# The order of the two branches in the masking of attention scores, in a decoder layer on one core

### What does this kernel compute?

```python
scores = jnp.einsum('bhqd,bhkd->bhqk', qn, kn)          # qn, kn: normalised
scores = scores / temp[:, None, None, :]
kk = max(1, S // 4)                                      # 64 of 256
vals, idx = jax.lax.top_k(scores, kk)
w = jax.nn.softmax(vals, axis=-1)
attn = jnp.zeros((B * H * S, S), scores.dtype).at[rows, idx.reshape(-1, kk)].set(w.reshape(-1, kk)).reshape(B, H, S, S)
out = jnp.einsum('bhqk,bhkd->bhqd', attn, v)
```

### Which lines change?

The condition is turned round. The eight plain multiplications form the first block, directly behind the branch; the block for doubtful heads is now the second. `step.n`, the count of semaphore increments that the program keeps while it is built, needs no resetting in the first block any more.

```diff
-                with dve.If(n > 0):
+                with dve.If(n < 1):
+                    for k in range(HS):
+                        keep_above(k)
+                with dve.Else():
                     slow.wait(slow.mark(dve.scalar_tensor_tensor(
                         out=head_bits[:, 0:HS], in0=unsure_n[:, r, 0:HS], scalar=0.0, in1=bit_weights[:],
                         op0=ALU.is_gt, op1=ALU.mult, accum_out=head_bits[:, HS:HS + 1])))
...
                         with dve.Else():
                             step.n = before + k
                             keep_above(k)
-                with dve.Else():
-                    step.n = before
-                    for k in range(HS):
-                        keep_above(k)
                 step.wait(step.n)
                 dve.reciprocal(kept_inv[:, r], kept_sum[:, r]).then_inc(s_inv, 1)
```

### Where does the old version spend its time?

The page is one execution under the profiler, slowest core; times in us unless marked ns, Lnnn a source line. Parts: engine busy times, 40 slices in busy tenths (PEclk is TensorE's granted clock), DMA queues, the critical chain, the costliest instruction groups (busy, mean ns, idle before and its releaser), DMA issues. The chain is left out here.

```text
span 3547.5 us, 60354 instructions
## 1 busy us (share of the span) xinstructions
PE 2941.3 (83%) x16154; PEld 1611.4 (45%) x16154; DVE 2930.3 (83%) x10240; ACT 2137.8 (60%) x5970; POOL 1654.9 (47%) x2285
## 2 busy tenths in 40 slices
PE   6799888878988789888878888789878888878855
PEld 3345444444444345454444444444444444444433
DVE  3889888888888888888888888888888898888882
ACT  2666666655666556566655666567656566566541
POOL 4345445444544455444444454455434455445423
PEclk9899999999999899999998999999999999999977
DMA  5000000000000000000000000000000000000000
GB/s 204 7 16 22 22 23 19 23 5 22 22 22 20 4 22 22 22 23 17 8 22 22 23 19 23 4 23 22 22 20 7 19 22 23 22 19 16 4 16 12
DMA packets 43576, 80.46 MB, mean 23 GB/s; under 512 B 3786, under 2 KB 11978, under 8 KB 43058
## 3 DMA queue, kind: packets, MB, share of 16 engines
q1 hardware_dynamic: 41554, 69.18, 5.8%
q0 software_dynamic: 1504, 5.77, 0.5%
HBM read 58.16 MB, written 16.78 MB: 21 GB/s over the span
## 5 line engine op out<-in xcount | busy, mean ns | idle before, releaser
L517 POOL TENSOR_SCALAR probs<-probs,kept_inv 128x256 f32<-128x256 f32 x1024 | 486.9, 495 | 1077.8 <-DVE kept_inv L1771 1077.8
L1732 DVE SCALAR_TENSOR_TENSOR probs<-scores,threshold,probs 128x256 f32<-128x256 f32 x1006 | 431.0, 492 | 274.9 <-issue 232.7
L1684 DVE TENSOR_SCALAR near<-scores,flip 128x256 int32<-128x256 int32 x1024 | 492.4, 548 | 3.4
L772 ACT ACTIVATE scores<-score_ps,neg_guess 128x256 f32<-128x256 f32 x1024 | 396.8, 484 | 150.7 <-DVE kept_inv L1771 144.5
L807 ACT ACTIVATE probsT<-work_ps 128x512 f32<-128x512 f32 x512 | 294.2, 596 | 312.9 <-PE work_ps L1029 276.3
L1029 PE MATMUL work_ps<-ident,probs 128*128 128x128 f32 x2072 | 333.9, 298 | 165.7 <-POOL probs L517 105.9
L792 ACT ACTIVATE near<-scores 128x256 f32<-128x256 f32 x1024 | 412.4, 419 | 32.2 <-DVE nearest L1700 30.5
L1696 DVE MATCH_REPLACE8 near<-nearest,near 128x256 f32<-128x256 f32 x1024 | 406.7, 407 | 0.0
L1692 DVE MAX8 nearest<-near 128x8 f32<-128x256 f32 x1024 | 358.0, 410 | 6.3 <-DVE near L1684 4.7
L1700 DVE MAX8 nearest<-near 128x8 f32<-128x256 f32 x1024 | 356.9, 409 | 0.0
L484 POOL TENSOR_TENSOR inv_norm<-sumsq,minus_half 128x32 f32<-128x32 f32 x64 | 351.4, 5490 | 5.3
(11 more groups left out here) (171 smaller groups left out, 5498.3 us busy)
## 6 DMA issues: line engine op xcount, KB each, us to landing
x_in<-in_x_dram SPq DMA_DIRECT2D x32, 512.0 KB, 3.7
x_res<-in_x_dram SPq DMA_DIRECT2D x32, 512.0 KB, 4.4
out_dram<-rows SPq DMA_DIRECT2D x32, 512.0 KB, 3.1
c_sb<-in_ctx_dram SPq DMA_DIRECT2D x32, 256.0 KB, 2.7
scores<-in_L_ffn_W_dram SPq DMA_DIRECT2D x6, 1024.0 KB, 5.5
near<-in_L_ffn_W_dram SPq DMA_DIRECT2D x2, 1024.0 KB, 9.4
w_q<-in_L_attn_Wq_dram POOLq DMA_DIRECT2D x1, 1024.0 KB, 9.3
w_k<-in_L_attn_Wk_dram POOLq DMA_DIRECT2D x1, 1024.0 KB, 11.2
```

What stands on the lines that cost most here:

```text
L517: pool.tensor_scalar(probs[:, s % 2, h, j], probs[:, s % 2, h, j], kept_inv[:, s % 2, n:n + 1], 1.0, ALU.mult, ALU.mult).then_inc(s_pr, 1)
L772: last = act.activation(scores[:, s % 2, h, j], score_ps[:, j, h], ACT.Identity, bias=neg_guess[:, t, n:n + 1])
L1684: last = dve.tensor_scalar(near[:, h, j].bitcast(I32), scores[:, r, h, j].bitcast(I32), flip[:, r, n:n + 1].bitcast(I32), None, ALU.bitwis ...
L1732: step.mark(dve.scalar_tensor_tensor(out=probs[:, r, h, j], in0=scores[:, r, h, j], scalar=threshold[:, r, k:k + 1], in1=probs[:, r, h, j] ...
```

### How long did it take before?

| | |
|---|---|
| median of 3 runs | 3552.21 us (3548.09 to 3561.80) |
| the profiled execution | 3549.33 us |
| its span | 3547.5 us |
| TensorE (PE) busy | 2941.3 us, 83% |
| VectorE (DVE) busy | 2930.3 us, 83% |
| ScalarE (ACT) busy | 2137.8 us, 60% |
| GpSimd (POOL) busy | 1654.9 us, 47% |
| mean granted clock of TensorE | 0.931 |

### Faster or slower?

The edit saved 2.7% of the run time.

The changed kernel took 3455.1 us (median of 4 runs, 3452.61 to 3463.03) against 3551.72 us before. The ratio is 0.9729, with a 95% interval of 0.9714 to 0.9743: 97 us less, 2.7%. The span of its profiled execution is 3450.8 us, and the mean granted clock of TensorE is 0.935 (0.931 before), a rise of 0.4% beside a time that fell by 2.7%.

The account below looks back on a forecast made before the run. VectorE, together with TensorE, was taken to bound the kernel, both busy 83% of the span. Of 131 us excess gap time 107 us would be hidden, 70% of that counted: 75 us less, 3477 us, range 3425 to 3537 us.

Parts of the forecast that it names:

- the gaps without a releaser come from the jump to instructions that are not there: Before the multiplications in 95 of 128 maskings: 232.7 us idle, 131 us of it above 1.07 us each, from missing instructions.
- up to 2.9 us of each fetch is hidden: Plain multiplications queued during the jump hide up to 2.9 us per fetch: 8.7 of 10.7 us a pass, 107 of 131.
- the four fetches all start with the jump: At four places of the two-batch loop, the long jump lands on missing instructions; excesses 4.87, 2.2, 2.3 and 1.3 us.
- the entry of 1.07 us stays: Before the multiplications, the least gap, taken for loading the count, comparing and branching, remains about 1.07 us.
- 70% of it reaches the end: Of 107 us hidden on VectorE, 75 us shorten the kernel, as TensorE is as busy and has its own waits.
- That nothing is hidden: Rival: jump taken only after the multiplications, 2.3 us stall in one or two more maskings; about 3600 us; slower: chance 0.04.
- A queue that holds only two multiplications ahead: Weaker rival at the jump: hides 0.8 us four times a pass, about 50 us, 35 us left: 3517 us; no chance given.
- That the code merely moved: Rival named with the experiments, not in the prediction: code moved against the blocks in which instructions come; no chance given.

### Why was the prediction right, and which of its sizes were off?

The forecast was 3477 us, 75 us less, in a range from 3425 to 3537 us; measured were 3455.1 us, 96.6 us less than the 3551.72 us before (ratio 0.9729, 0.9714 to 0.9743).

**The main cause.** Before, the zero-count branch jumped over 153 instructions for doubtful heads to reach the multiplications, and VectorE stood still while it did so: 1.05 to 1.21 us with the load of the count at two places where the instructions were there, and some 2.3 us more at four of the eight maskings in each pass of its loop (two batches), where they had to be fetched. Now the multiplications come first, and the jump is taken some 1.0 us after the first of them starts, while they keep VectorE busy for 3.3 us. The evidence is a pair of kernels with the same instructions at the same places, in the changed order and moved so that four fetches in each pass start only with the jump: 3460.65 us with the jump free, 3582.25 us with the jump bound to the end of the multiplications. The overlap of jump and work is worth 121.6 us there. In the changed kernel as it stands it is worth about 55 us: with the jump bound to the end of the multiplications that kernel took 3510.33 us. The other 41 us of the gain stay even then; there at three of the four places the packet is on its way before the jump, under the multiplications. The number of instruction packets is the same before and after (362 and 363), so the change saved no fetch.

**Step: the gaps without a releaser come from the jump to instructions that are not there.** Right. At a gap of 2.31 us the trace has an 8 KB instruction packet 1.8 us before the multiplications start. With the doubtful block cut so that the jump passes 25 instructions, the order of before showed no packet inside a gap, and its unnamed gaps came to 37.3 us in place of 232.7. The Trainium skill, "Runtime: NRT & Kernel Launch", section "Instruction fetch mechanics", states that a taken branch to a target outside the two blocks that are held forces a fetch before execution goes on. By that rule the trace agrees: counted in blocks of 8 KB, just the four jumps of a pass that land two blocks on have a packet inside the gap in the kernel before, 1.8 us ahead of the first multiplication.

**Step: up to 2.9 us of each fetch is hidden.** Right in kind. What is left before the reciprocal in the changed kernel is 0.36 to 0.65 us at the sixth masking and up to 0.38 us at the fourth. The prediction put the excess at the worst place, the third, at 4.87 us, from a gap of 5.94 us that is the longest seen there (median 5.2); the packet comes 1.8 us before the multiplications there too, so that some 2.3 us of it was fetch, and for the rest VectorE most likely waited for ScalarE's exponentials, which the trace names there once the fetch is gone. The gap fell from 5.2 to 1.5 us (medians), but the wait for ScalarE's signs right behind that masking rose from 0.3 to 3.0 us. Together the two shrank by 0.5 us only.

**Step: the four fetches all start with the jump.** Wrong for three of them. At the third, fourth and fifth masking the needed block is asked for before the jump is taken, as the multiplications run on into the next block: a wait for all eight multiplications on the jump brought back 2.8 us at the sixth masking alone, and the kernel took 3510.33 us, not the 3535 or more expected. It made no odds for the forecast: moved so that all four start with the jump, the changed order took 3460.65 us.

**Step: the entry of 1.07 us stays.** This is the term that was mis-sized. The entry was no constant of 1.07 us: it was 0.10 us before the change at the second masking. And it shrank: from 1.21 to 0.77 us at the first, from 1.05 to 0.58 at the eighth and from 1.94 to 1.52 at the seventh, because the long jump costs about 0.45 us even when its target is there, and is no longer part of it. With the wait on the jump 0.57 us stood between the last multiplication and the reciprocal where 0.04 us stood without it. By the medians the gaps of a pass shrank by 12.2 us, what is left before the reciprocal taken off, where the forecast had 8.7: 1.4 us of the difference lie at the four maskings without a fetch, to which the forecast gave nothing, and the rest at the four with one. Over the kernel VectorE's idle time before the multiplications fell by 164.1 us, with 8.9 us given back before the reciprocal, where the forecast had 107 us.

**Step: 70% of it reaches the end.** 97 us of time came of 155 us of idle time, 62%. VectorE now waits 49.4 us more for ScalarE's signs and 17.1 us more for TensorE, and 11.8 us of the 97 are less busy time, so that of the 155 us some 85 reached the end. The two errors of the sum, 107 us in place of 155 and 70% in place of 62%, pull against each other, which helped the forecast. The share is no constant: between the jump free and the jump held back at every masking, in the pair moved by 111 instructions, it was 121.6 us of 167 (73%), and with the old order moved by 28 instructions 37 of 113 us (33%).

**The rivals.** That nothing is hidden (about 3600 us) did not happen, but the kernel that was made to behave so took 3582.25 us. A queue that holds only two multiplications ahead (3517 us) is out: the jump is taken when the third has barely started, with five and more behind it. That the code merely moved is out as the main cause: the order of before, moved by 28 instructions so that one fetch in a pass was still exposed instead of four, gained 37 us, and the changed order, moved so that all four fetches start with the jump, was still 87 us faster than the kernel before (3460.65 against 3547.53 us).

What stays open: how the 55 us that need the overlap divide between the bare jump and the one exposed fetch of a pass. In the pair with a short block, where nothing is fetched inside a gap, the order was worth 12 us; there the jump was also a cheaper one at four of the eight places (0.11 to 0.13 us against about 0.45).

### What carries over to other kernels?

Where a branch skips a long rarely used block, put the common work straight behind the branch and the long block last, so that the jump is taken with work queued behind it; count what that work covers against the 2.8 us that a jump with a fetch and the 0.5 us that one without it took here. Idle time without a releaser that returns at the same place of every pass can be a sign of the program's layout: look for an instruction packet in it. A gap ahead of an engine's work is worth only what the next wait does not take back: where ScalarE was late anyway (at the third and seventh of the eight maskings of a pass), shortening it by 3.7 and 0.4 us brought 0.5 us and nothing.

### What did the runs show of the hardware that was not expected?

A jump into another block of instructions cost about 0.45 us of bare time with its target there, whether it passed 153 instructions (1.21 against 0.77 us at the first masking) or 25 (1.18 against 0.77 us at the fifth); a jump over 25 instructions inside its block cost 0.11 to 0.13 us (0.73 against 0.60 us at the eighth). A jump with a fetch took 2.8 us: 1.0 us to the 8 KB packet and 1.8 us from it to the next instruction.

The instructions came in blocks of 8 KB on VectorE, and running into a new block already asks for the next one: with the jump bound to the end of the multiplications, which last 3.3 us or more, a packet still came 1.2 to 1.7 us after their start at the three maskings where, by the count, they cross into a new block. The Trainium skill, "Runtime: NRT & Kernel Launch", section "Instruction fetch mechanics", speaks of blocks of 16 KiB; the packets of this queue are of 8.2 KB (2.97 MB in 362), and a count by 128 instructions fits which maskings stalled where one by 256 does not, so the measurement decides.

Fillers of one semaphore increment each, run once ahead of the loop, changed the time of the whole kernel: 28 of them made the kernel before 1.0% faster (0.9881 to 0.9914), and moved a gap of 21.0 us to a line that had none.
